# Graph convolution: projections in two column groups over halves of the nodes, a chunkwise wait, and results kept on the chip

### Which function is being tuned?

```python
def conv(x, A, W1_t, W2_t, W1_c, W2_c, W1_s, W2_s, W_gcn, tcn_w, tcn_b, res_w, res_b, ln_g, ln_b):
    x_res = conv2d(swapaxes(x, 1, 2), res_w, res_b)
    xc = swapaxes(attention(swapaxes(x, 1, 2), W1_c, W2_c), 1, 2)        # over the channels
    xt = swapaxes(attention(swapaxes(xc, 1, 3), W1_t, W2_t), 1, 3)       # over the time steps
    s = softmax((xt @ W1_s @ W2_s) @ xt.T / sqrt(192))                   # 512 x 512 over the nodes, per sample; rank 10
    h = einsum('bnm,bmct->bnct', s * A[None], xt)
    g = einsum('bnct,cf->bnft', h, W_gcn)
    y = relu(conv2d(swapaxes(g, 1, 2), tcn_w, tcn_b) + x_res)
    return layernorm_over_features(y) * ln_g + ln_b
# reference: x = x + conv0(norm(x)); x = x + experts(norm(x)); x = x + conv1(norm(x)); x = x + ternary_ffn(norm(x))
```

### Which lines change?

The projections of a sample go to TensorE as two groups of 64 output partitions: nodes 0 to 255 to partitions 0 to 63 and nodes 256 to 511 to partitions 64 to 127. So one ScalarE copy of 128x256 takes the place of two of 30x512, and four VectorE instructions over 30x256 that of two over 30x512. The first half of the convolved slab, which lies in the other PSUM bank, no longer waits for u and v. The result of graph_conv is written to the SBUF buffer `slabs`, and the next stage reads it from there: x1 and x3 with their stores and loads are gone, and so are the waits on them.

```diff
 def projections(b, q, i):
     pe.wait_ge(kw_sb, ready(b))
     pe.wait_ge(xn_in[q], dma_ready(i))
     for h in range(2):
-        last = nc.tensor.matmul(psz[0:HALF, 1, :], kw[q][0:HALF, h, 0:HALF], xnT[q][0:HALF, h, :],
-                                start=(h == 0), stop=(h == 1))
+        for j in range(2):
+            last = nc.tensor.matmul(psz[UV * j:UV * j + UV, 1, 0:NODES], kw[q][0:HALF, h, 0:UV],
+                                    xnT[q][0:HALF, h, NODES * j:NODES * j + NODES],
+                                    start=(h == 0), stop=(h == 1))
     last.then_inc(uv_done, 1)
 def conv_slab(b, q):
-    pe.wait_ge(uv_sb, ready(b))
+    pe.wait_ge(kw_sb, ready(b))
     for k in range(NK):
+        if k == 2:
+            pe.wait_ge(uv_sb, ready(b))
         for h in range(2):
...
 # VectorE, split_uv
-    for out, high, c, rows in ((u[q], s.uh, 0, psz[0:KR, 1, :]),
-                               (v[q], s.vh, 1, psz[VROW:NPROJ, 1, :])):
-        last = nc.vector.scalar_tensor_tensor(out=out[0:KR, :], in0=high[0:KR, :],
-                                              scalar=s.lowmask[0:KR, c:c + 1], in1=rows,
-                                              op0=ALU.mult, op1=ALU.add)
+    for j in range(2):
+        for out, row in ((u[q], UV * j), (v[q], UV * j + VROW)):
+            rows = slice(row, row + KR)
+            last = nc.vector.scalar_tensor_tensor(out=out[0:KR, NODES * j:NODES * j + NODES],
+                                                  in0=s.uvh[rows, :], scalar=s.lowmask[rows, 0:1],
+                                                  in1=psz[rows, 1, 0:NODES],
+                                                  op0=ALU.mult, op1=ALU.add)
 # ScalarE, high_uv
-    nc.scalar.activation(s.uh[0:KR, :], psz[0:KR, 1, :], ACT.Copy)
-    nc.scalar.activation(s.vh[0:KR, :], psz[VROW:NPROJ, 1, :], ACT.Copy).then_inc(uv_high, 1)
+    nc.scalar.activation(s.uvh[:, :], psz[:, 1, 0:NODES], ACT.Copy).then_inc(uv_high, 1)
 # VectorE, residual
-    dve.wait_ge(sent[q], dma_free(i))
-    nc.vector.tensor_tensor(y[q][:, :, :], dv[q][:, :, :], xr[q][:, :, :], ALU.add).then_inc(out_done, 1)
+    nc.vector.tensor_tensor(s.slabs[:, :, bass.ds(b * CT, CT)], dv[q][:, :, :], xr[q][:, :, :],
+                            ALU.add).then_inc(out_done, 1)
 # queue of SyncE in graph_conv
-    def store(b, q):
-        sp.wait_ge(out_done, ready(b))
-        sp.dma_start(x_out[b], y[q][:, :, :]).then_inc(sent[q], 16)
...
 # normalise of layer 0's second part: loads of xa left out, TensorE reads s.slabs
-    pe.wait_ge(xa_in[b % 4], (b // 4 + 1) * 16)
+    if not route:
+        pe.wait_ge(xa_in[b % 4], (b // 4 + 1) * 16)
...
 # feed_forward: ring of six loaded slabs left out, TensorE and VectorE read s.slabs
-    pe.wait_ge(slab_in[b % RING], (b // RING + 1) * 16)
...
-                               xa[b % RING][:, k, P * h:P * h + P], s.ident[:, :])
+                               s.slabs[:, k, W * b + P * h:W * b + P * h + P], s.ident[:, :])
```

More of the change, by code:

```diff
@@ L35 @@
 P = 128
+UV = 2 * VROW
 NK = N // P
+NODES = N // 2
 HALF = CT // 2
@@ L364, in normalise, with slab @@
             "xn_turned nodes_sb logits_done raw_done column_sums sums_taken")
-        xa = [s.xa0, s.xa1, s.xr0, s.xr1]
+        xa = None if route else [s.xa0, s.xa1, s.xr0, s.xr1]
+        def slab(b, k, h):
+            if route:
+                return s.slabs[:, k, CT * b + HALF * h:CT * b + HALF * h + HALF]
+            return xa[b % 4][:, k, HALF * h:HALF * h + HALF]
         xn = pairs(halves_of(s.xnT0, s.xnT1) + [t[0:HALF, :] for t in (s.e0, s.e1, s.p0, s.p1)])
@@ L379, in load @@
                 def load(b):
-                    since(sp, logits_done if route else slab_turned, b - 3)
+                    since(sp, slab_turned, b - 3)
                     sp.dma_start(xa[b % 4][:, :, :], src[b]).then_inc(xa_in[b % 4], 16)
@@ L384, in _ @@
                     consts.first(sp)
-                load(0)
-                load(1)
+                if not route:
+                    load(0)
+                    load(1)
                 if consts:
                     consts.rest(sp)
-                load(2)
-                load(3)
+                if not route:
+                    load(2)
+                    load(3)
                 for b in range(B):
@@ L396, in _ @@
                         sp.dma_start(xn_rows[b][:, h, :], xn[b % 4][h]).then_inc(sent[b % 4], 16)
-                    if b + 4 < B:
+                    if not route and b + 4 < B:
                         load(b + 4)
@@ L416, in turn_slab @@
                             last = nc.tensor.transpose(psx[b % D][0:HALF, h, P * k:P * k + P],
-                                                       xa[b % 4][:, k, HALF * h:HALF * h + HALF], s.ident[:, :])
+                                                       slab(b, k, h), s.ident[:, :])
                     last.then_inc(slab_turned, 1)
@@ L423, in logits @@
                         for k in range(NK):
-                            last = nc.tensor.matmul(psl[0:HALF, at:at + E], xa[b % 4][:, k, HALF * h:HALF * h + HALF],
+                            last = nc.tensor.matmul(psl[0:HALF, at:at + E], slab(b, k, h),
                                                     s.wr[:, k, :], start=(k == 0), stop=(k == NK - 1))
@@ L781, with graph_conv @@
 CENTRE_STEPS, NORM_STEPS = 3, 6
-def graph_conv(nc, s, tag, xn_rows, x_in, x_out, prefetch=None):
+def graph_conv(nc, s, tag, xn_rows, x_in, prefetch=None):
     with ExitStack() as ctx:
-        (xn_in, xr_in, sent, kron_done, kw_done, kw_sb, uv_done, uv_high, uv_sb, z_done, z_sb,
+        (xn_in, xr_in, kron_done, kw_done, kw_sb, uv_done, uv_high, uv_sb, z_done, z_sb,
          score_done, nmax_done, expd, probs, probs_turned, probs_turned_sb, y_done, relu_done, stats_done,
@@ L795, in graph_conv @@
             tag,
-            "xn_in*2 xr_in*2 sent*2 kron_done kw_done kw_sb uv_done uv_high uv_sb z_done z_sb "
+            "xn_in*2 xr_in*2 kron_done kw_done kw_sb uv_done uv_high uv_sb z_done z_sb "
             "score_done nmax_done expd probs probs_turned probs_turned_sb y_done relu_done stats_done "
@@ L817, in _ @@
                     sp.sem_inc(xr_in[q], 16)
-                    sp.sem_inc(sent[q], 16)
                 def load(b, q):
@@ L841, in _ @@
                         load(i * 2 + q + 3, 1 - q)
-                        store(i * 2 + q, q)
                         load_residual(i * 2 + q + 2, q)
                 load(B - 1, 1)
[L845 to L850, removed]
+                for b in range(B - 2, B):
+                    load_residual(b, b % 2)
             def item_turns(eng, turn):
@@ L1038, in divide, with residual @@
                                             ALU.mult).then_inc(scaled, 1)
-                def residual(b, q, i):
+                def residual(b, q):
                     dve.wait_ge(gained, ready(b))
                     dve.wait_ge(base_done, ready(b))
-                    dve.wait_ge(sent[q], dma_free(i))
-                    nc.vector.tensor_tensor(y[q][:, :, :], dv[q][:, :, :], xr[q][:, :, :], ALU.add).then_inc(out_done, 1)
+                    nc.vector.tensor_tensor(s.slabs[:, :, bass.ds(b * CT, CT)], dv[q][:, :, :], xr[q][:, :, :],
+                                            ALU.add).then_inc(out_done, 1)
                 def turn(b, q, i, softmax=True, project=True, norm=True, kron=True, total=True):
@@ L1059, in turn @@
                     if total:
-                        residual(b - 2, q, i - q)
+                        residual(b - 2, q)
                     if norm:
@@ L1144, in copy_turned, with relu @@
                     nc.scalar.activation(pt[k % 2][:, :], pst[k % 2][:, :], ACT.Copy).then_inc(probs_turned_sb, 1)
-                def relu(b, q, i):
+                def relu(b, q):
                     act.wait_ge(y_done, ready(b))
                     act.wait_ge(out_done, free(b, 2))
-                    act.wait_ge(sent[q], dma_free(i))
                     nc.scalar.activation(slab(y[q]), psy[:, :, 0:2 * CT], ACT.Relu).then_inc(relu_done, 1)
@@ L1159, in turn @@
                     if norm:
-                        relu(b - 1, r, i)
+                        relu(b - 1, r)
                     if softmax:
@@ L1965, in round, with feed_forward @@
             nc.vector.tensor_scalar((s.wup, s.wdn)[c // self.CHUNKS][:, at:at + self.CHUNK], self.raw[c], -1.0, None, ALU.max)
-def feed_forward(nc, s, x_in, x_out):
+def feed_forward(nc, s, x_out):
     ROOT = float(np.sqrt(np.float64(QB)))
@@ L1976, in feed_forward @@
     STEPS = TOKENS // W
-    RING, SLABS = 6, 4
+    SLABS = 4
     assert STEPS * W == TOKENS and P % C == 0 and CT % C == 0
     with ExitStack() as ctx:
-        (slab_in, sent, consts_set, raw_turned, stats_done, quant_done, square_steps, var_done,
+        (sent, consts_set, raw_turned, stats_done, quant_done, square_steps, var_done,
          rstd_done, shift_done,
@@ L1984, in feed_forward @@
             "ff",
```

(32 more changed lines are left out.)

### What does the profiler show before the change?

How to read it: one execution, slowest core, us unless ns; L and a number is a source line. 1 busy time by engine, 2 the same in 40 slices (tenths; PEclk the granted TensorE clock), 3 DMA queues, 4 the chain that set the end, 5 groups by cost and what they waited for, 6 DMA issues and landing times. The chain is left out here.

```text
span 1612.0 us, 25621 instructions
## 1 busy us (share of the span) xinstructions
PE 1377.9 (85%) x8186; PEld 1145.1 (71%) x8202; DVE 955.3 (59%) x2027; ACT 716.2 (44%) x1227; POOL 591.8 (37%) x904
## 2 busy tenths in 40 slices
PE   5788999999398499999999994677899999936997
PEld 5686888878398488888888783666688788833554
DVE  4403788888444764445544433646278888855985
ACT  5432555555154332333333322522255555524996
POOL 1100365665511246655575432100026556560000
PEclk8798999999656699999999995578799999977999
DMA  7461122212276236554574626874112122212321
GB/s 238 123 194 40 40 69 70 77 59 78 75 237 222 88 111 146 105 116 110 124 148 77 123 26 169 294 254 116 40 33 77 59 78 68 61 57 78 102 76 60
DMA packets 105615, 173.99 MB, mean 108 GB/s; under 512 B 14768, under 2 KB 47168, under 8 KB 105540
## 3 DMA queue, kind: packets, MB, share of 16 engines
q1 hardware_dynamic: 83268, 128.95, 25.7%
q0 software_dynamic: 16384, 31.51, 11.3%
q10 hardware_dynamic: 5888, 12.59, 2.2%
HBM read 106.91 MB, written 66.10 MB: 107 GB/s over the span
## 5 line engine op out<-in xcount | busy, mean ns | idle before, releaser
L929 PE MATMUL g_y<-L_z,L_pt 128*128 128x192 f32 x1024 | 198.4, 338 | 1.5 <-ACT L_pt L1144 0.5
L929 PEld LDWEIGHTS g_y<-L_z,L_pt 128*128 128x128 f32 x1024 | 168.0, 194 | 6.8 <-ACT L_pt L1144 6.8
L1089 POOL TENSOR_TENSOR L_xr<-L_xr,L_lnb 128x192 f32<-128x192 f32 x128 | 105.6, 852 | 171.4 <-DMA L_xr<-x 93.4
L1486 POOL DMA_INDIRECT sums<-x_yo,x_places x64 | 102.9, 1609 | 136.0 <-ACT x_yo L1725 125.9
L1136 ACT ACTIVATE L_e<-g_s,L_nm 128x512 f32<-128x512 f32 x128 | 88.0, 687 | 78.2 <-DVE L_nm L977 77.1
L1096 POOL TENSOR_TENSOR L_t<-L_rstd 128x48 f32<-128x48 f32 x96 | 28.9, 301 | 224.9 <-DVE L_rstd L1031 219.9
L897 PE MATMUL g_z<-L_kw,L_xnT 96*128 96x192 f32 x512 | 91.8, 331 | 20.8 <-DVE L_v L1007 20.5
L897 PEld LDWEIGHTS g_z<-L_kw,L_xnT 96*128 96x128 f32 x512 | 82.3, 189 | 30.0 <-DVE L_v L1007 30.0
L1615 DVE TENSOR_TENSOR x_mid<-ex_g,x_sig 128x480 f32<-128x480 f32 (+1 forms) x48 | 31.4, 654 | 120.2 <-ACT x_sig L1716 120.2
L986 DVE SCALAR_TENSOR_TENSOR L_p<-L_e,L_rl,L_adj 128x512 f32<-128x512 f32 x128 | 99.1, 774 | 4.5
L977 DVE TENSOR_REDUCE L_nm<-g_s 128x1 f32<-128x512 f32 x128 | 87.5, 684 | 22.7 <-PE g_s L906 21.9
(11 more groups left out here) (352 smaller groups left out, 3574.4 us busy)
## 6 DMA issues: line engine op xcount, KB each, us to landing
L_xnT<-xn_rows SPq DMA_DIRECT2D x48, 384.0 KB, 3.4
x<-L_y SPq DMA_DIRECT2D x32, 384.0 KB, 2.9
xn_rows<-L_xnT SPq DMA_DIRECT2D x54, 192.0 KB, 4.1
L_xr<-in_x SPq DMA_DIRECT2D x24, 384.0 KB, 3.5
L_xr<-x SPq DMA_DIRECT2D x24, 384.0 KB, 3.8
L_raw<-xn_rows SPq DMA_DIRECT2D x16, 384.0 KB, 4.9
ff_xa<-x SPq DMA_DIRECT2D x12, 512.0 KB, 4.2
out_x<-ff_yo SPq DMA_DIRECT2D x16, 384.0 KB, 2.6
```

Of the source, the lines that this page charges most:

```text
L929: last = nc.tensor.matmul(out, pt[k % 2][:, P * c:P * c + P], z[q][:, c, :], start=False, stop=(c == NK - 1))
L1089: last = nc.gpsimd.tensor_tensor(v_, v_, gain(s.lnb), ALU.add)
L1486: nc.gpsimd.indirect_dma_start(sums, row(places[e % 2][:, 1, t:t + 1]), yo[t % 4][:, :], None, compute_op=ALU.add).then_inc(sent[t % 4], 16)
```

### How fast was the old version?

| | before |
|---|---|
| median of 3 runs | 1605.48 us (1602.06 to 1621.79) |
| profiled execution, its own time | 1613.76 us |
| span of the profile | 1612.0 us |
| mean granted TensorE clock, whole span | 0.895 |
| graph_conv of layer 0, stretch 120 to 432 us: TensorE / VectorE / ScalarE / GpSimd busy | 278.2 / 226.8 / 150.5 / 153.8 us |
| graph_conv of layer 1, stretch 1120 to 1428 us: the same | 282.2 / 225.0 / 149.8 / 143.0 us |

### What was expected?

TensorE was taken as graph_conv's busiest engine, with VectorE's turn nearly as long. 19 us in graph_conv plus 13 us at stage ends make 32, plus 3 for TensorE getting ahead: likeliest 1570 us, 1550 to 1588 in 8 of 10 cases.

### Did it help?

Run time went down by 3.6%.

The kernel after takes 1548.72 us (median of 4 runs, 1544.68 to 1554.25) against 1603.77 us before (4 runs, 1599.72 to 1621.79): the ratio is 0.9638, with a 95% interval of 0.9557 to 0.9719. The two profiled executions have spans of 1612.0 and 1552.4 us.

The account below looks back on a forecast made before the run.

Parts of the forecast that it names:

- runs beside computation and gives nothing: Stage ends: beyond the last store and first load, the bulk of stores and loads overlaps computation, worth 0 us.
- 13 us for both layers: Stage ends: the last store and first load of each layer go, 6 to 7 us each, 13 us.
- 0.6 us a turn: graph_conv: gain taken per turn from the shorter wait ahead of the convolved slab, 19 us over both stages.
- plus 3: Allowance of 3 us for TensorE getting ahead in places.
- not all of TensorE's wait would become time: graph_conv: some 30 us of waits ahead of the slab vanish, but VectorE's turn is nearly as long; 19 us taken.
- 0.5 to 0.6 us: graph_conv: VectorE's 1.18 us idle ahead of u shrinks, 0.35 us work is added, leaving this gain a turn.
- the first half of the slab would run inside the wait: graph_conv: the convolved slab's first half, about 1.3 us of TensorE, runs inside what remains of the wait for v.
- a shorter projection gives little: graph_conv: side-by-side column groups would shorten the projections, but VectorE would then set the pace; nothing counted.
- The rival: graph_conv: tile-change drains and short VectorE instructions delay softmax 0.5 us net a turn, 16 us lost, 1620 us; no separate chance.

### Why was the prediction wrong in size?

**The main cause: the second normalise (31 of the 60 us between the profiles) had run at half TensorE's clock, because TensorE waited for loads that the change removes.** This is the stage that reads the results of layer 0's graph_conv, one slab for each of 16 samples. Before, TensorE stood idle for 3.10 us until the fifth slab had come from DRAM; then its granted clock was 0.50 (1.2 GHz) for 39 us and a sample took 5.2 us. After, the slabs lie on the chip, the clock is 0.98 and a sample takes 2.7 us. Three runs show that it is the gap and not the traffic. With one awaited load put into the kernel after, a gap of 5.76 us brought the clock to 0.50 for 13 us, and the kernel took 1558.44 us instead of about 1548, half of it for the gap and half for the clock. With all 16 loads issued and none awaited by TensorE, at 330 GB/s, the clock stayed at 1.00 for the first 29 us at the full pace, until the stores held TensorE up, and the kernel took 1554.70 us. And the kernel before with more idle matmuls in its waits, all loads kept, took 1598.70 instead of 1609.06 us, its clock at 1.00 and a sample at 3.4 us. Seven intervals of a sample at 5.2 instead of 2.7 us make 17 us; 4.6 us are the stage end, some 5 us are waits for loads (3.10, 0.17 and 1.43 us); the rest, some 4 us, lies in the last samples, partly at 0.50 again behind the wait of 1.43 us.

**The step that failed: that the bulk of the stores and loads "runs beside computation and gives nothing".** The prediction priced the loads by the first wait of each stage, 13 us for both layers; the two ends and feed_forward gave 4.6 and 6.4 us, as it said for the latter. It did not look at the loads inside the next stage. With graph_conv changed and the slabs still going through DRAM the kernel took 1575.07 us, and with them on the chip 1547.95 (there with the projections in another order, which cost nothing): the stores and loads were worth 27 us and not 13. The profile before showed the price, in the twelfth of its slices, from 443 to 484 us:

```profile
PE   5788999999398499999999994677899999936997
PEclk8798999999656699999999995578799999977999
```

TensorE is 9 tenths busy there at a granted clock of 5 tenths, and eight matmuls of 128x128 take 1.9 us instead of 1.04. The stage looked full, and yet a sample could go from 5.2 to 2.7 us.

**Right in the profiles: graph_conv.** 0.6 us a turn (one sample of 16 in each layer), 19 us, plus 3 were forecast; a turn went from 17.1 to 16.4 us, and the two stages are 11.1 and 10.8 us shorter. The kernel before with the new projections, copies and waits but with its stores and loads took 1575.07 us against 1613.52, with graph_conv 25.9 us shorter in its profile. By these medians the new graph_conv gave 38 us, not 22; the 12 us beyond what graph_conv itself shows are not located. They may be the clock of the second normalise once more: the four runs near 1575 us had a mean granted clock of 0.901 to 0.905, the kernel before 0.890 to 0.905, and no trace of these four shows where.

**Right: that not all of TensorE's wait would become time, since VectorE comes next.** VectorE stood idle for 1.18 us a turn until ScalarE had copied v. Two copies of 0.59 us became one of 0.38 us, and four VectorE instructions of 0.47 us replaced two of 0.73, 0.4 us more. VectorE gets back 0.7 to 0.8 us net, which is the gain of a turn. The forecast was 0.5 to 0.6 us; the wait of 1.18 us went whole, which it had not counted on. TensorE's wait moved from the slab to the probabilities, 1.33 us in a turn.

**Half right: that the first half of the slab would run inside the wait.** It does, but no gain of it can be seen: with the slab waiting whole again the kernel took 1548.12 us, a ratio to the kernel before of 0.9646 against 0.9638. The shorter projections don't make a turn in mid-stage shorter either (next point). That leaves the shorter copy as what does the work, though no run has the copy alone.

**Right in kind: that a shorter projection gives little.** The projections went from 1.88 to 1.08 us of TensorE. Computed twice, so that they took 1.95 us again, they left a turn in mid-stage at 16.45 us and the kernel at 1556.39 us, 8 us above the 1548.12 of the kernel with the whole wait, where turns paced by TensorE throughout would have made it 27. With them doubled, TensorE set the pace mainly in the second and third turn of each stage, 16.3 us against 15.4 to 15.6. So the projections' own share is at most some 8 us.

**The rival did not come true.** TensorE draining at each change of tile and a softmax delayed by the short VectorE instructions should have given 1620 us; the projections became shorter, and the extra 0.4 us on VectorE was less than what the copy freed.

**Open** is how long the clock stays low, and what else lowers it. It was 39 us before, 13 us with a single gap of 5.76 us, and 57 us behind a wait of 1.68 us in the profiled run of the new graph_conv with its loads kept, whose other runs were 20 us faster at a higher mean clock. In the run with the filled waits it fell at 503 us with no idle stretch in front of it, once the slabs were all turned and TensorE had only the matmuls of 8 columns and the idle ones left. The kernel before scatters over 25 us (1596.03 to 1621.52 us on one chip) at mean clocks from 0.909 to 0.891, the kernel after over 10 us.

### What carries over to other kernels?

Price a load not only by the wait it causes but by what TensorE does afterwards: read the granted clock of every stage and the duration of one known matmul in it, and where the stage is busy at 0.50, look for an idle stretch in front of it, though not every fall had one here. Transfers that TensorE didn't wait for cost little here even at 330 GB/s (7 us for 16 loads). One awaited load in a dense stage can cost several times its wait: 3.10 us of waiting were followed by 17 us of loss in the kernel before, though 5.76 us by only 6 in the changed one. When two engines are nearly level, as TensorE and VectorE are in graph_conv, shortening one engine's wait only helps by what the other gets back, so ask first which engine's chain is left without idle time.

### What did the runs show of the hardware?

- The narrow projections were faster on TensorE than expected: 8 matmul records of 256 columns in 1.08 us, where 4 of 512 had taken 1.88 us for the same data. Start times come in pairs some 0.01 us apart, a pair every 0.21 to 0.27 us. The Trainium skill, TensorEngine Tiling (Array Packing), section Key Properties, says that different tiles can load weights and multiply in parallel, and the pairs agree. That the order of the groups in the program made no difference (1.09 us) was not expected and is not explained here.
- A low clock can outlast its cause by far: 39 us at 0.50 behind an idle stretch of 3.10 us, though TensorE was busy 38 of them.
- The clock can also fall with no idle stretch in front: with filled waits it was 1.00 from 456 to 500 us, and from 503 us ten matmuls took 2.48 us instead of 1.36 while TensorE stayed busy.
- DMA queues at 99% and 330 GB/s left the matmuls of TensorE at their full pace, 1.04 us for eight, for 29 us.
